# State products of both batches together, state matrix by halves of the heads, in a fused layer and expert kernel

**Profiler page.** One profiled execution on the slowest core, in us unless ns is written; L12 is line 12 of the kernel. 1 busy time (PEld: TensorE's weight loads), 2 busy tenths in 40 slices (PEclk: granted clock), 3 DMA queues, 4 the chain that ended last, 5 costly groups with the idle time before them and its releaser, 6 DMA issues. The chain is left out here.

```text
span 1721.9 us, 31397 instructions
## 1 busy us (share of the span) xinstructions
PE 1555.4 (90%) x9263; PEld 1128.6 (66%) x9264; DVE 973.9 (57%) x2309; ACT 728.7 (42%) x1592; POOL 789.2 (46%) x678
## 2 busy tenths in 40 slices
PE   7999999997699999999999870399999999999997
PEld 6999999983665775766757440266666666566564
DVE  5555554531667999999999655143443434343343
ACT  2524343430857857758668110133333333333332
POOL 4330300001032338778776767455455545455554
PEclk9999999997789999999999575699999999999999
DMA  7220000003433553534433110477677777767765
GB/s 275 80 62 1 13 1 14 1 13 117 145 105 96 157 149 95 160 104 121 127 91 105 39 39 2 158 159 183 165 168 168 166 175 171 184 160 195 158 111 99
DMA packets 97702, 195.19 MB, mean 113 GB/s; under 512 B 38391, under 2 KB 46879, under 8 KB 92880
## 3 DMA queue, kind: packets, MB, share of 16 engines
q0 software_dynamic: 36992, 88.26, 23.7%
q1 hardware_dynamic: 60624, 105.78, 20.0%
HBM read 144.15 MB, written 49.84 MB: 113 GB/s over the span
## 5 line engine op out<-in xcount | busy, mean ns | idle before, releaser
L1917 PE MATMUL moe_ps_gu<-moe_wgu,moe_xt 128*128 x960 | 332.6, 490 | 0.0
L1775 POOL DMA_INDIRECT out_h<-moe_yy,moe_idx_s x121 | 190.8, 1577 | 253.8 <-DVE moe_idx_s L1837 112.5
L1029 POOL DMA_INDIRECT scratch_slots<-lay_toki,lay_slot x192 | 218.0, 1136 | 57.3 <-issue 57.2
L1917 PEld LDWEIGHTS moe_ps_gu<-moe_wgu,moe_xt 128*128 128x128 f32 x960 | 173.8, 191 | 97.2 <-issue 1.5
L1814 ACT ACTIVATE moe_sl<-moe_ps_gu 128x192 f32<-128x192 f32 x120 | 39.6, 330 | 366.0 <-PE moe_ps_gu L1917 366.0
L1305 PE MATMUL lay_ring<-head_wout,lay_yb 128*128 128x512 f32 x384 | 171.8, 601 | 3.3 <-POOL lay_yb L1001 3.3
L1444 DVE SCALAR_TENSOR_TENSOR lay_xa<-lay_ring,head_cw,lay_xa 128x378 f32<-128x378 f32 (+5 forms) x240 | 141.6, 609 | 50.3 <-ACT lay_xa L1092 44.4
L1221 PE MATMUL lay_ring<-lay_xnt,win_sb 128*128 128x128 f32 (+2 forms) x1152 | 161.2, 285 | 1.5 <-ACT lay_zs L1161 0.7
L1769 POOL DMA_INDIRECT moe_xg<-scratch_xg,moe_idx_g x123 | 131.0, 1065 | 48.2 <-issue 23.6
L1221 PEld LDWEIGHTS lay_ring<-lay_xnt,win_sb 128*128 128x128 f32 (+2 forms) x1152 | 144.3, 192 | 6.9 <-ACT lay_zs L1161 1.8
L247 POOL TENSOR_TENSOR tok_vv<-tok_w 128x512 f32<-128x512 f32 x16 | 16.6, 1038 | 262.6 <-ACT tok_w L449 227.1
(11 more groups left out here) (291 smaller groups left out, 2943.9 us busy)
## 6 DMA issues: line engine op xcount, KB each, us to landing
lay_m<-scratch_cum SPq DMA_DIRECT2D x16, 1536.0 KB, 9.0
moe_wgu<-in_wgu SPq DMA_DIRECT2D x32, 768.0 KB, 5.3
moe_wd<-in_wd SPq DMA_DIRECT2D x32, 384.0 KB, 7.2
out_h<-lay_hres SPq DMA_DIRECT2D x48, 128.0 KB
scratch_xg<-lay_x SPq DMA_DIRECT2D x48, 128.0 KB
win_sb<-in_win SPq DMA_DIRECT2D x1, 4384.0 KB, 16.4
tok_u_raw<-in_tok_u SPq DMA_DIRECT2D x16, 256.0 KB, 4.3
tok_v_raw<-in_tok_v SPq DMA_DIRECT2D x16, 256.0 KB, 4.7
```

The costliest lines, as they stand in the source:

```text
L1029: pool.indirect_dma_start(out=a["slots"], out_offset=bass.IndirectOffsetOnAxis(ap=slot[i % 2][:, j, k:k + 1], axis=0), in_=toki[i % 2][:, ...
L1775: pool.indirect_dma_start(out=a["out"], out_offset=bass.IndirectOffsetOnAxis(ap=idx_s[n][:, 0:1], axis=0), in_=yy[n][:], in_offset=None, b ...
L1917: last = mm(ps_gu[b][:], xt[b][:, t], wgu[:, bass.ds(r * KD + t, 1)].rearrange("p o n -> p (o n)"), start=t == 0, stop=t == KD - 1)
```

**Starting point.**

- time, median of 3 runs: 1730.07 us (1727.66 to 1734.97)
- profiled execution, its span: 1721.9 us
- TensorE matmul busy: 1555.4 us, 90%
- VectorE busy: 973.9 us, 57%
- ScalarE busy: 728.7 us, 42%
- GpSimd busy: 789.2 us, 46%
- stretch 610 to 670 us: PE 59.72, DVE 56.36, ACT 45.24, POOL 36.22 us, granted clock 1.00
- stretch 670 to 730 us: PE 57.02, DVE 56.42, ACT 39.17, POOL 45.75 us, granted clock 1.00

**Task.**

```python
zxbcdt = jnp.einsum('btd,pd->btp', x, W_in)          # x: 16 x 192 x 512
dt = jax.nn.softplus(dt + dt_bias)                   # 16 heads of 64 channels, state 64
xBC = jax.nn.silu(conv(xBC))                         # 4 taps
dA = jnp.exp(dt * A)
def step(h, inp):
    dA_t, dt_t, B_t, x_t, C_t = inp
    h = h * dA_t[:, :, None, None] + jnp.einsum('bh,bn,bhp->bhpn', dt_t, B_t, x_t)
    return h, jnp.einsum('bhpn,bn->bhp', h, C_t)
y = ys.transpose(1, 0, 2, 3) + D[None, None, :, None] * xh
y = y * jax.nn.silu(z)
y = y * jax.lax.rsqrt(jnp.mean(y * y, axis=-1, keepdims=True) + RMS_EPS) * norm_w
return jnp.einsum('bti,di->btd', y, W_out)
```

**Patch.** The unit of work for products, decays, state matrix and gates was one batch of the pair with all heads; now it is one half of the heads for both batches. `state_products` takes two banks and does both batches for each channel tile. The decays of the half of the heads include the half of `m1`; before, all of `m1` went with the first batch. The second state matrix is made in two parts of four heads for both batches, the gate in four instructions of half the size in place of two, and the loads of the cumulated sums in four of half the size.

```diff
@@ -486,6 +486,7 @@
 D_IN = 1024
 MI = D_IN // P
 NH, HP, NS = 16, 64, 64
+HH = NH // 2
 TAPS = 4
 PAD = TAPS - 1
 
@@ -942,10 +943,12 @@
                         sp.wait_ge(td_in_done, n + 1)
                         sp.dma_start(a["cum"].rearrange("b h t -> h b t"), td_in[0:NH]).then_inc(cum_out, 16)
                         sp.wait_ge(cum_out, n * 16 + 16)
-                        for b in range(2):
+                        for half in range(2):
                             if i >= 0:
-                                sp.wait_ge(ring_pe, made("y", i, b * 4 + 3))
-                            sp.dma_start(m0[:, b], a["cum"][b:b + 1].rearrange("b h t -> b (h t)").to_broadcast([P, NH * SEQ]).rearrange("p (h t) -> p h t", h=NH)).then_inc(cum_in, 16)
+                                sp.wait_ge(ring_pe, made("y", i, half * 4 + 3))
+                            hs = slice(half * HH, (half + 1) * HH)
+                            for b in range(2):
+                                sp.dma_start(m0[:, b, hs], a["cum"][b:b + 1, hs].rearrange("b h t -> b (h t)").to_broadcast([P, HH * SEQ]).rearrange("p (h t) -> p h t", h=HH)).then_inc(cum_in, 16)
                         for b in range(2):
                             sp.dma_start(m1[b * S1:(b + 1) * S1], a["cum"][b:b + 1, :, S0:SEQ].to_broadcast([S1, NH, S1])).then_inc(cum_in, 16)
                         if i >= 0:
@@ -995,11 +998,13 @@
                     for h in range(2):
                         gather_rows(hres[i % 2][:, 1 + h], "ptab", i, h, gat_p[i % 2])
 
-                def gate_y(i, b):
+                def gate_y(i, half):
                     pool.wait_ge(z_done, i * MI + MI)
-                    pool.wait_ge(skip_done, i * N_Y + b * 4 + 4)
-                    nc.gpsimd.tensor_tensor(yb[:, :, :, b], yb[:, :, :, b], zs[:, :, b].rearrange("p m (k i) -> p m k i", i=BLK),
-                                            ALU.mult).then_inc(y_done, 1)
+                    pool.wait_ge(skip_done, i * N_Y + half * 4 + 4)
+                    ms = slice(half * 4, half * 4 + 4)
+                    for b in range(2):
+                        nc.gpsimd.tensor_tensor(yb[:, ms, :, b], yb[:, ms, :, b], zs[:, ms, b].rearrange("p m (k i) -> p m k i", i=BLK),
+                                                ALU.mult).then_inc(y_done, 1)
 
                 def square_sums(i):
                     pool.wait_ge(sq_done, i + 1)
@@ -1131,13 +1136,14 @@
                         nc.scalar.activation(x2[:, j, 0:D], hres[k % 2][:, j], ACT.Identity, bias=nmr[:, j:j + 1],
                                              scale=rstd[:, j:j + 1]).then_inc(x2_done, 1)
 
-                def decays(i, b):
-                    for h in range(NH):
-                        last = nc.scalar.activation(m0[:, b, h], m0[:, b, h], ACT.Exp, bias=td[:, b, h:h + 1], scale=-1.0)
-                    if b == 0:
-                        for h in range(NH):
-                            last = nc.scalar.activation(m1[:, h], m1[:, h], ACT.Exp, bias=td[:, 2, h:h + 1], scale=-1.0)
-                    last.then_inc(e_done, 1)
+                def decays(i, half):
+                    for h in range(half * HH, (half + 1) * HH):
+                        nc.scalar.activation(m1[:, h], m1[:, h], ACT.Exp, bias=td[:, 2, h:h + 1], scale=-1.0)
+                    for m2 in (2 * half, 2 * half + 1):
+                        for b in range(2):
+                            for h in range(4 * m2, 4 * m2 + 4):
+                                last = nc.scalar.activation(m0[:, b, h], m0[:, b, h], ACT.Exp, bias=td[:, b, h:h + 1], scale=-1.0)
+                        last.then_inc(e_done, 1)
 
                 def steps_out(i):
                     nc.scalar.activation(dtn[:], dtn[:], ACT.Ln, bias=1.0).then_inc(sp_done, 1)
@@ -1156,26 +1162,26 @@
                         nc.scalar.activation(lg[:], lg[:], ACT.Exp).then_inc(lge_done, 1)
                     if pairs(n):
                         for k in range(MI):
-                            if k == 0 and pairs(i):
-                                act.wait_ge(y_done, i * 2 + 2)
+                            if k in (0, 4) and pairs(i):
+                                act.wait_ge(y_done, i * 4 + (4 if k else 2))
                             nc.scalar.activation(zs[:, k], halves("z", n, k), ACT.Silu).then_inc(z_done, 1)
                         x_silu(n, 0)
                         x_silu(n, 1)
                         step_columns(n)
                     for k in range(MI):
                         if pairs(n):
-                            if k == 0 and pairs(i):
-                                act.wait_ge(skip_done, i * N_Y + N_Y)
+                            if k in (0, 4) and pairs(i):
+                                act.wait_ge(skip_done, i * N_Y + (N_Y if k else N_Y // 2))
                             first_tap(n, "x", k, k)
                         if k == 5 and pairs(r):
                             act.wait_ge(oht_pe, r + 1)
                             nc.scalar.copy(oht[:], q_sim).then_inc(oht_done, 1)
                         if k == 3 and pairs(i):
-                            act.wait_ge(y_done, i * 2 + 2)
+                            act.wait_ge(y_done, i * 4 + 4)
                             nc.scalar.activation(sq[:].rearrange("p m t -> p (m t)"), yb[:].rearrange("p m k b i -> p (m k b i)"),
                                                  ACT.Square).then_inc(sq_done, 1)
                     if pairs(n):
-                        act.wait_ge(cum_in, n * 64 + 64)
+                        act.wait_ge(cum_in, n * 96 + 96)
                         act.wait_ge(td_done, n + 1)
                         decays(n, 0)
                         for c in range(2, N_CONV):
@@ -1226,20 +1232,22 @@
                         last = tr(out[:, :, (1 + h) * BLK:(2 + h) * BLK], zt[:, h, col:col + w], ident[:])
                     last.then_inc(ring_pe, 1)
 
-                def state_products(i, b, m2):
-                    out = take_bank("y", i, b * 4 + m2)
+                def state_products(i, m2):
+                    out = take_bank("y", i, 2 * m2), take_bank("y", i, 2 * m2 + 1)
+
                     for m in (2 * m2, 2 * m2 + 1):
                         c0 = (m % 2) * SEQ
-
-
-                        for h in (2 * m, 2 * m + 1):
-                            p0 = (h % 2) * HP
-                            mm(out[p0:p0 + HP, c0:c0 + SEQ], xdt[:, b, h * HP:(h + 1) * HP], m0[:, b, h], start=True, stop=False)
-                        for h in (2 * m, 2 * m + 1):
-                            p0 = (h % 2) * HP
-                            last = mm(out[p0:p0 + HP, c0 + S0:c0 + SEQ], xdt[b * S1:(b + 1) * S1, 2, h * HP:(h + 1) * HP],
-                                      m1[b * S1:(b + 1) * S1, h], start=False, stop=True)
-                    last.then_inc(ring_pe, 1)
+                        for b in range(2):
+                            for h in (2 * m, 2 * m + 1):
+                                p0 = (h % 2) * HP
+                                mm(out[b][p0:p0 + HP, c0:c0 + SEQ], xdt[:, b, h * HP:(h + 1) * HP], m0[:, b, h], start=True, stop=False)
+                        for b in range(2):
+                            for h in (2 * m, 2 * m + 1):
+                                p0 = (h % 2) * HP
+                                last = mm(out[b][p0:p0 + HP, c0 + S0:c0 + SEQ], xdt[b * S1:(b + 1) * S1, 2, h * HP:(h + 1) * HP],
+                                          m1[b * S1:(b + 1) * S1, h], start=False, stop=True)
+                            if m == 2 * m2 + 1:
+                                last.then_inc(ring_pe, 1)
 
                 def token_rows(i):
                     pe.wait_ge(xn_done, i + 1)
@@ -1300,7 +1308,7 @@
                 def output(i, j):
                     out = take_bank("o", i, j)
                     if j == 0:
-                        pe.wait_ge(y_done, i * 2 + 2)
+                        pe.wait_ge(y_done, i * 4 + 4)
                     for m in range(MI):
                         last = mm(out[:], yb[:, m, j].rearrange("p b i -> p (b i)"), wout[:, m], start=m == 0, stop=m == MI - 1)
                     last.then_inc(ring_pe, 1)
@@ -1343,14 +1351,14 @@
                     if pairs(i):
                         pe.wait_ge(m_done, i * 3 + 1)
                         pe.wait_ge(xdt_done, i * N_XT + N_XT)
-                        for m2 in range(4):
-                            state_products(i, 0, m2)
+                        state_products(i, 0)
+                        state_products(i, 1)
                     if listed_late(w) and not pairs(n):
                         places(w)
                     for m2 in range(4):
-                        if pairs(i):
-                            pe.wait_ge(m_done, i * 3 + 2 + m2 // 2)
-                            state_products(i, 1, m2)
+                        if pairs(i) and m2 in (1, 2):
+                            pe.wait_ge(m_done, i * 3 + 1 + m2)
+                            state_products(i, m2 + 1)
```

(23 more changed lines are left out.)

**Effect.** The edit cost 0.94% of the run time.

The changed kernel takes 1743.1 us (median of 18 runs, 1727.9 to 1752.9) against 1727.7 us before (18 runs, 1719.0 to 1735.0): a ratio of 1.0094, 95% interval 1.0075 to 1.0113, so 15.4 us slower. The runs of the changed kernel also spread more, over 25 us in place of 16, and the longer ones have by and large the lower mean granted clock: 0.936 in the run of 1727.9 us, 0.922 in that of 1752.9 us. The profiled execution is this slowest one (span 1750.8 us); the one shown of before has a clock of about 0.94 over its 1721.9 us.

The account below looks back on a forecast made before the run. TensorE, nearly always busy in the layer stage, and VectorE almost as much were taken as the bound; projections 2.4 us later a pair, 1.4 absorbed or regained, gave +1.0 in each of seven pairs, about +7: 1737 us, range 1722 to 1750.

Parts of the forecast that it names:

- The new wait: Second half of each pair: fifth and sixth banks' products wait for VectorE's first skip, TensorE idle some 2.9 us.
- the sum: Projections about 2.4 us later a pair, 1.4 us absorbed or regained: about +1.0 us for each of seven pairs.
- The gain that was under-sized: Main products of both batches in a row overlap better, hiding up to 0.25 us in each of 64 tiles.
- the likeliest case: Whole kernel: about +7 us, 1737 us predicted; slower 0.44, same 0.42.
- what was to be absorbed: TensorE's waits for VectorE late in each pair, 2.2 us, absorb much delay; 1.4 us absorbed or regained.
- The rival forecast of 1716 us: Overlapping matmuls hide up to 0.25 us in each of 64 tiles, waits absorbed, near 1716 us; faster 0.14.

**Why the prediction was right in its direction and short in its size.**

The forecast was 1737 us, some 7 us slower than the 1730 us known then; measured were 1743.1 us, 15.4 us or 0.94% over the kernel before. The new wait was foreseen. That the kernel came out slower was not for the reason forecast, the length of that wait, and in that the direction was luck: with the clock held up the same waits for VectorE leave the kernel as fast as before.

**The main cause.** The changed kernel is slower because TensorE falls to half its clock behind a wait of 3.5 us that taking two PSUM banks together creates in seven of the eight pairs. With that wait only filled by useless products, no other line changed and the second half still held back until VectorE's first skip (the step that reads and frees the first bank), the kernel takes 1725.3 us in place of 1743.1, the same as the kernel before (ratio 0.9990, 0.9970 to 1.0010). In the profiled execution, the slowest of the changed kernel's, six iterations of the layer loop take 438.1 us in place of 412.7, and the time lost to the lower clock, estimated from the granted clock of each, is 36.5 us in place of 4.8. By this estimate the clock accounts for all of the 25.4 us there, and the rest of the change wins some 6.

**The wait was read rightly.** The prediction said that the fifth and the sixth product of a pair, whose banks are now taken together, must wait for VectorE's first skip, with VectorE's state matrix ahead of it grown from 3.4 to 4.4 us, and that TensorE would idle for 2.9 us. Measured are 4.1 us for the state matrix and 24.5 us of waits in seven pairs, 3.5 us each; the products of the first half end earlier, which lengthens the wait. With one bank taken at a time, and all else of the change kept, the wait falls to 0.8 us and the time to 1729.2 us.

**The step that failed: the sum held no term for the clock.** It took all work behind the wait at the full rate. Rows of the changed kernel show the main products of a channel tile in 1.55 us behind the wait, 0.87 ahead of it. In the kernel before, with the fifth product made to wait for the sixth bank as well and no other change, TensorE idles 2.3 us in a typical pair, runs at a clock of 0.50 for more than 20 us, and the kernel takes 1783.1 us in place of 1725.6. With that wait filled with useless products it takes 1740.9. The price of these waits is then mostly the work behind them at half the rate, not their own length. The Trainium skill, "TensorE: Matmul & The Clock Gate", section "HAM oscillation — how this bites in real kernels", describes waits between bursts of matmuls after which each next burst starts at half the clock; the traces here agree in that, with 0.50 behind idle times of 3.7 and of 2.3 us, though behind some waits of the changed kernel the first products still ran at full rate (0.87 us behind idle times of 3.59 and 3.38) and the clock fell one to two us later.

**The gain that was under-sized.** The prediction allowed up to 0.25 us for each of 64 channel tiles when both batches are multiplied in a row, and left it out of the likeliest case. It is 0.41 us: a tile of both batches takes 1.07 us from start to start (687.37 to 688.44) where it took 2 x 0.74. That is 26 us over 64 tiles, by this sum about as much as the waits of 24.5 us. It fits that with the waits filled and the clock held up, the six iterations take 411.5 us in place of 412.7, with 2.8 us in place of 4.8 lost to the clock. The idle times of the weight loads ahead of the tail products fall from 42.3 us in 128 places to 24.3 in 64. The Trainium skill, "TensorEngine Tiling (Array Packing)", section "Key Properties", says that a change of the tiling mode drains the engine; the order of the changed kernel has half as many changes between 128-row and 64-row products, and half as many of these idle times, which agrees, though no run here took the drain by itself.

**The step that did not hold: what was to be absorbed.** 1.4 us a pair were to come back, mostly from TensorE's waits for VectorE late in the pair. Those were 15.6 us in sum before and are 13.8 us after, 0.3 us a pair. So the forecast of 7 us more lies near what the change costs with the clock held up (0.1% less, 1.7 us, with the wait filled) only because two errors, this one and the product rate, lay on opposite sides.

**The other side.** The rival forecast of 1716 us, by overlapping products, had its rate right and more; it failed at the waits and the clock. What VectorE does more, and the halves of decays, gates and loads, is worth little: a kernel that keeps them all and takes one bank at a time has a ratio of 1.0024 (1.0001 to 1.0047).

The spread of the runs goes with the clock, too. The changed kernel ran between 1727.9 us at a mean clock of 0.936 and 1752.9 us at 0.922. In its trace the clock falls behind each of these waits, but for very different times: of the six iterations counted, two lose 1.4 us each to it, two 6.7 and two some 10. What decides that, and whether it makes all of the spread, is not settled by these runs.

**What to carry to other kernels.**

When a change opens a new idle time of some microseconds (here 2.3 to 3.7) on a matmul engine that is otherwise always busy, price the work behind the gap at half the rate as a rival forecast, not only the gap: a look at the granted clock in stretches of a few microseconds shows it. Count such losses over the same work in each kernel, not over the same stretch of time. Two results that are needed together tie their producer to the later of two free buffers, so before grouping work look up which buffer of the ring comes free last, and what the engine that frees it does first. To tell a wait from its effect on the clock, fill it with work of no use and leave everything else in place.

**What was not expected of the hardware.**

Behind an idle time of 2.3 us the clock fell to 0.50, and then stayed there for more than 20 us of uninterrupted matmul work (627.7 to about 650 us), longer than behind the idle times of 3.7 us of the changed kernel, where it was some 9 us in one pair (693.9 to about 703) and some 17 in another (547.8 to 565). Behind router logits, products with 32 columns, it fell once with no idle time longer than 0.7 us in the 8 us ahead. And useless products made a kernel 18 us faster.
